# Passages between the stages of a fused transformer block: first loads, first moments and last stores moved across the barriers

## The chip, the cores and the metric

The kernel runs on one core of one Trainium2 chip. The metric is the device time of one execution, in microseconds (us). An engine here is one of TensorE (PE in the rows, with PEld for its weight loads), VectorE (DVE), ScalarE (ACT), GpSimd (POOL) and SyncE (SP, which issues every DMA of this kernel).

## The reference

The input x has shape (4, 64, 128, 128): four batches, 64 rows of channels, and images of 128 x 128. Cut to what matters:

```python
# convolutional block
t = ln_c(x).reshape(4, 64, 16384).transpose(0, 2, 1)   # normalised over the last axis
h = t @ w_embed                                        # 64 -> 128 channels
img = ln(h, g1, b1)
q, k, v = split(img @ w_qkv)
x1 = window_attention(first half of the heads, windows of 128 x 4) + depthwise 3x3 conv of v
x2 = window_attention(second half, windows of 4 x 128) + depthwise 3x3 conv of v
h = h + concat(x1, x2) @ w_proj + b_proj
h = h + gelu(ln(h, g2, b2) @ w_fc1 + b_fc1) @ w_fc2 + b_fc2
x = x + (h @ w_out).transpose(0, 2, 1).reshape(4, 64, 128, 128)
# mixture of experts, 8 experts of 128 x 128, two per token
t = x.reshape(4, 8192, 128)
x = t + sum over the top two of gate * (ln(t) @ expert_w[e] + expert_b[e])
```

## The kernel before

For each of the four batches the kernel runs three stages, A, B and C, and after the last batch one stage D for all of them.

- **Stage A** takes the batch in 32 pairs of row groups (`NP`). For each pair SP loads 128 KB twice into `xa` (`a_load`), DVE computes the moments (`x_moments`, L1071), POOL the reciprocal root (`x_rstd`, L1329), DVE normalises into `xan` (`normalise_x`, L1077), PE embeds (L587), DVE takes the moments of the embedding (`embedded_moments`), POOL finishes them, ACT normalises (L883), PE turns (L597), and ACT writes the image `imgT` (L891). `xan` is stored to a scratch in HBM as well (`a_store`).
- **Stage B** is the window attention, 64 windows a batch, in slots of a software pipeline: projections, scores, row maxima on DVE, exponentials on ACT, values, and the convolution on POOL. It reads `imgT` and writes `att`.
- **Stage C** takes 32 windows: it recomputes h from the scratch, adds the projected attention, and runs the norm, the MLP and the output product. SP loads the two inputs of a pair of windows (`c_load`, four DMAs) into `imgT` and stores a result pair of 128 KB twice (`c_store`). The last operation of a pair is DVE's L1189. Steps are software-pipelined over three windows: M, N and A of `c_step` are the oldest, the middle and the newest of them. `c_load`, `fc1` and `c_out` use the memory of the image.
- **Stage D** is the mixture of experts in 32 steps of eight tiles: SP loads 512 KB (`d_load`), DVE takes moments, POOL the root, ACT normalises (`norm`, L1004), PE turns (L845) and makes the logits, DVE gates, PE runs the experts, and ACT, DVE and POOL combine.

What sets the order around the change: each engine runs its own program in order and waits on semaphores. Between two stages stands a barrier, `phase_end`: every engine, SP too, drains and counts itself in, and none goes on before all five have. SP issues DMAs in program order; each issue of 128 KB takes about 0.6 us of its time. Stage A starts with an empty pipeline: DVE must take moments, wait for POOL, normalise, and do this three times before the first pair's embedding can be followed. Before a barrier at the end of C, SP issues its last store, then the eight loads for the next stage A, and waits until all stores have landed.

## Time and profile before

| what | us |
|---|---|
| median of three runs | 5743.07 |
| lowest and highest | 5742.52, 5744.57 |
| the profiled execution's own time | 5745.69 |
| its span (first to last instruction on the core) | 5743.5 |

The times of the trace are counted from the start of the span. Read from the first and the last work of each kind, the stages of the second batch stand at about 1276 to 1369 (A), 1369 to 2236 (B), 2236 to 2522 (C); the next batch's stage A follows. Stage D runs from about 5037 to the end. TensorE is busy for 5328.7 us of the span, VectorE for 4499.3, ScalarE for 3764.7, GpSimd for 3679.7, and the mean granted clock of TensorE is 0.955 of its full 2.4 GHz. A busy TensorE says little of how it is used, so the rows below look at what it waited for at the passages.

### The profile page before, as it was taken

Reading aid. Unit: us, or ns where it says so; the run is one execution under the profiler, and the core shown is the slowest. Engines: PE = TensorE matmul, PEld = TensorE weight load, DVE = VectorE, ACT = ScalarE, POOL = GpSimd, SP = SyncE. Lnnn points to the kernel's source line nnn. Section 1 sums busy time; section 2 is a strip of 40 time slices with the busy share of each in tenths; the row PEclk is TensorE's granted clock in tenths of the full one; section 3 lists DMA queues with packets and bytes.
Section 4 is the critical chain, followed back from the end, with each engine's and each line's share of the span. In section 5 each row is a group of like instructions: output and inputs, shape, how many; then the busy total and the mean of one; then the engine's idle time right before and its main releaser. Section 6 shows DMA issues by size and latency. Waiting matters only on the chain.

```text
span 5743.5 us, 112540 instructions
## 1 busy us (share of the span) xinstructions
PE 5328.7 (93%) x31662; PEld 1894.0 (33%) x31662; DVE 4499.3 (78%) x11445; ACT 3764.7 (66%) x8149; POOL 3679.7 (64%) x6550
## 2 busy tenths in 40 slices
PE   5999998987999998978999998969999999978888
PEld 3222222433222223443222223442222223434443
DVE  6999997557999996567999995568999984567777
ACT  5777886326777885346778884356778873356666
POOL 5888885126888883136888882147888871157777
PEclk6999999997999999987999999978999999989999
DMA  3222221112222221121222221121222211111111
GB/s 73 42 43 42 42 42 42 44 51 57 42 42 42 42 42 42 44 68 41 42 42 42 42 42 43 45 66 41 43 42 42 43 36 50 39 51 52 48 48 44
DMA packets 330230, 262.75 MB, mean 46 GB/s; under 512 B 89744, under 2 KB 288208, under 8 KB 329680
## 3 DMA queue, kind: packets, MB, share of 16 engines
q1 hardware_dynamic: 329680, 256.35, 19.3%
q8 instruction: 231, 3.78, 0.3%
q14 instruction: 319, 2.61, 0.2%
HBM read 69.39 MB, written 50.33 MB: 21 GB/s over the span
## 4 chain that ended last, share of the span: by engine, by line
PE 79%; DVE 8%; ACT 4%; issue 3%; POOL 3%; SPq 1%; DMA 1%; DVEq 0%; POOLq 0%; ACTq 0%
PE ps L675 18%; PE ps L632 11%; PE ps L646 8%; PE ps L638 8%; PE ps L765 8%; PE ps L781 5%; PE ps L683 5%; PE ps L689 3%; PE ps L718 3%; PE ps L789 2%; PE ps L790 2%; DVE stat L1061 2%; PE ps L727 2%; ACT work L1004 1%; PE ps L825 1%
## 5 line engine op out<-in xcount | busy, mean ns | idle before, releaser
L1116 DVE TENSOR_REDUCE mx<-ps 128x1 f32<-128x512 f32 x4096 | 2601.2, 684 | 256.8 <-PE ps L646 246.2
L915 ACT ACTIVATE work<-ps 128x512 f32<-128x512 f32 x4096 | 2228.8, 599 | 677.7 <-PE ps L638 657.6
L646 PE MATMUL ps<-work 64*128 64x512 f16 x4096 | 1577.0, 389 | 38.7 <-DMA work<-parts 31.3
L632 PE MATMUL ps<-work 64*128 64x512 f16 x4096 | 1234.2, 382 | 5.0 <-issue 4.4
L638 PE MATMUL ps<-work 64*128 64x512 f16 x4096 | 1216.7, 378 | 0.0
L1407 POOL TENSOR_TENSOR cv_acc<-cv_acc,cv_tmp 128x192 f32<-128x192 f32 (+1 forms) x1792 | 1128.6, 630 | 0.0
L1401 POOL TENSOR_SCALAR cv_tmp<-vT,cw 128x192 f32<-128x192 f32 (+1 forms) x2048 | 899.8, 443 | 319.9 <-POOL cv_acc L1407 319.9
L675 PE MATMUL ps<-work,vaug 128*20 128x512 f32 x8192 | 1080.5, 599 | 18.9 <-ACT o_sb L927 10.5
L978 ACT ACTIVATE work<-ps,cols 128x512 f32<-128x512 f32 x512 | 351.9, 688 | 757.9 <-PE ps L765 754.5
L1316 POOL TENSOR_TENSOR lnr<-mv,konst 128x4 f32<-128x4 f32 (+1 forms) x224 | 45.8, 204 | 1049.3 <-DVE mv L1066 1049.3
L632 PEld LDWEIGHTS ps<-work 64*128 64x128 f16 x4096 | 234.4, 94 | 1179.3 <-ACT work L915 867.2
L825 PE MATMUL ps<-work,att 128*128 128x512 f32 x1024 | 482.6, 605 | 74.7 <-ACT imgT L992 63.9
L646 PEld LDWEIGHTS ps<-work 64*128 64x128 f16 x4096 | 379.7, 93 | 437.5 <-DVE mx L1116 226.3
L765 PE MATMUL ps<-imgT 128*128 128x512 f32 x1024 | 483.3, 594 | 3.6 <-DVE imgT L1184 3.6
L992 ACT ACTIVATE imgT<-ps,work 128x128 f32<-128x128 f32 x1024 | 287.8, 369 | 154.5 <-PE ps L825 154.5
L638 PEld LDWEIGHTS ps<-work 64*128 64x128 f16 x4096 | 383.3, 95 | 2.9 <-issue 1.0
L1061 DVE BATCH_NORM_STATS2 stat<-ps 128x6 f32<-128x128 f32 x1024 | 220.1, 283 | 145.4 <-PE ps L798 129.2
L1395 POOL TENSOR_SCALAR cv_acc<-vT,cw,cb 128x256 f32<-128x256 f32 x256 | 141.5, 553 | 277.3 <-ACT mxb L943 244.7
L1370 POOL TENSOR_TENSOR parts<-qk_sb,parts 128x512 f16<-128x512 f32 x256 | 296.5, 1158 | 20.5
L683 PE MATMUL ps<-imgT,wqk 128*128 128x512 f32 x512 | 299.3, 669 | 4.5 <-ACTq L345 3.6
L1318 POOL TENSOR_TENSOR lnr<-lnr,konst 128x4 f32<-128x4 f32 (+1 forms) x224 | 286.6, 1279 | 17.6 <-POOL lnr L1316 0.2
L825 PEld LDWEIGHTS ps<-work,att 128*128 128x128 f32 x1024 | 180.3, 190 | 331.9 <-issue 243.5
(132 smaller groups left out, 7008.8 us busy)
## 6 DMA issues: line engine op xcount, KB each, us to landing
work<-parts SPq DMA_DIRECT2D x4096, 32.0 KB, 2.0
work<-in_x SPq DMA_DIRECT2D x128, 128.0 KB, 2.7
xn_scratch<-work SPq DMA_DIRECT2D x128, 128.0 KB, 2.4
imgT<-xn_scratch SPq DMA_DIRECT2D x128, 128.0 KB, 2.7
imgT<-in_x SPq DMA_DIRECT2D x128, 128.0 KB, 2.7
x_scratch<-imgT SPq DMA_DIRECT2D x128, 128.0 KB, 2.3
att<-x_scratch SPq DMA_DIRECT2D x32, 512.0 KB, 4.0
out<-work SPq DMA_DIRECT2D x32, 512.0 KB, 3.2
```

Source lines behind the costliest of these rows:

```text
L632: pe.matmul(a_bank(n), kcat[rows, t.T.q, h, P * i:P * i + P], qcat[rows, t.T.q, h, :], start=True, stop=False, tile_position=(HALF * odd, ...
L638: pe.matmul(a_bank(n), units[rows, :], qmax[rows, t.T.q % 2, h, :], start=False, stop=True, tile_position=(HALF * odd, 0), skip_group_chec ...
L646: pe.matmul(v_bank(n), qcat[rows, win.q, mh, P * mi:P * mi + P], kcat[rows, win.q, mh, :], start=True, stop=True, tile_position=(HALF * od ...
L675: mm = pe.matmul(O[32 * j:32 * j + VW, :], vaug[:, win.v, 2 * (g % 2) + g // 2, j, :], probs[:, (U * n + NH * g + j) % PROBS, :], start=(g ...
L683: pe.matmul(a_bank(n), wqk[:, t.P.branch, :], qk_view(t.P), start=True, stop=True).then_inc(s_af, 1)
L765: pe.matmul(CF[f % 2], fc1[:, P * f:P * f + P], c_mT[:, M.k % 2, :], start=True, stop=True) \
L825: mm = pe.matmul(DY[t % 2][:, h, :], d_xT[:, cur.k, t, :], d_ew[:, 4 * h:4 * h + 4, :].rearrange("p e n -> p (e n)"), start=True, stop=True)
L915: act.activation(probs[:, (U * t.nT + u) % PROBS, :], a_bank(n), ACT.Exp).then_inc(s_ae, 1)
L978: act.activation(c_g[:, M.k % 4, f, :], CF[f % 2], ACT.Gelu, bias=BF1[f]).then_inc(c_gl, 1)
L1116: dve.tensor_reduce(mx[:, win.q % 2, odd, 0, unit:unit + 1], v_bank(n), AX.X, ALU.max, negate=True) \
L1401: pool.tensor_scalar(tmp[n % 2][cut], src, wgt, 0.0, ALU.mult, ALU.add).then_inc(s_cvc, 1)
L1407: pool.tensor_tensor(acc[cut], acc[cut], tmp[(n - 1) % 2][cut], ALU.add).then_inc(s_cvc, 1)
```

## The change

Four things move, and no arithmetic is added or left out.

1. **B to C.** SP asks for `fc1` and the first four `c_load`s in the last slot of B in which a window is scored, after the last read of the image by the projection of v, in place of after the barrier.
2. **C to A.** SP asks for the next batch's four `a_load`s at the start of C, in place of at its end. The last step of C on DVE has, ahead of its last L1189, the function `first_x`: moments of pair 0, then twice a normalisation and the next moments. POOL makes three `x_rstd` after its part of C. `xan` and its small tiles get other addresses so that C doesn't overwrite them.
3. **C to D.** The expert weights are loaded at the start of the last C, the first four `d_load`s in its later part; DVE takes the moments of steps 0 and 1 ahead of its last L1189, POOL makes their roots, and ACT normalises step 0, all ahead of the barrier.
4. **Stores.** SP no longer waits for the stores of C at the barrier, and the last of them, for pair 31, is issued behind it. In the stage that follows POOL waits for all of them before its memsets of the image's edge, and ACT before its first write of the image; before D, SP waits.

The diff, cut to its core:

```diff
 SP, stage B
+                    if t.T and not t.R:
+                        sp.wait_ge(s_af, filled(a_no["v", t.nT]))
+                        sp.dma_start(fc1, w_fc1).then_inc(s_fc, DMA)
+                        for q in range(4):
+                            c_load(q, q)
 SP, stage C
                 phase_end(sp, b * 3 + 2)
-                sp.dma_start(fc1, w_fc1).then_inc(s_fc, DMA)
+                if b > 0:
+                    stores_landed(b)
+                if b + 1 < B:
+                    for i in range(A_X):
+                        a_load((b + 1) * NP + i)
+                else:
+                    load_expert_weights()
...
-                for q in range(4):
-                    c_load(q, q)
                 with sp.Fori(0, NP // 4 - 1) as it:
...
-                for q in range(4):
+                if b + 1 == B:
+                    sp.wait_ge(c_h, b * NW + 2 * G8)
+                    for q in range(4):
+                        d_load(q, q)
+                for q in range(3):
                     c_store(NP - 4 + q, q)
-                if b + 1 < B:
-                    for i in range(A_X):
-                        a_load((b + 1) * NP + i)
-                for q in range(2):
-                    sp.wait_ge(c_st[q], (b + 1) * (2 * DMA * NP // 2) + DMA)
-                    settle(sp)
                 phase_end(sp, b * 3 + 3)
+                c_store(NP - 1, 3)
 DVE
+            def first_x(n):
+
+                x_moments(n)
+                for i in range(2):
+                    normalise_x(n + i)
+                    x_moments(n + i + 1)
+            first_x(0)
             for b in range(B):
...
                     if M and M.k % 2 == 1:
                         q = M.k // 2
+                        if not N and b + 1 < B:
+                            first_x((b + 1) * NP)
+                        if not N and b + 1 == B:
+                            d_moments(Step(0, 0, 4))
+                            d_moments(Step(0, 1, 4))
                         dve.wait_ge(c_y, b * NP + M.half + 3)
 ACT
                 stages(act, NW, 8, 3, c_step)
+                if b + 1 == B:
+                    for h in range(2):
+                        norm(Step(0, 0, 4), h)
                 phase_end(act, b * 3 + 3)
 POOL
+            for n in range(3):
+                x_rstd(n)
             for b in range(B):
+                if b > 0:
+                    for q in range(2):
+                        pool.wait_ge(c_st[q], b * (2 * DMA * NP // 2) + DMA)
+                        settle(pool)
                 pool.memset(imgT[:, 0:EDGE + ROW], 0.0)
...
                 stages(pool, NW, 8, 3, c_step)
+                if b + 1 < B:
+                    for i in range(3):
+                        x_rstd((b + 1) * NP + i)
+                else:
+                    pool.wait_ge(c_nm, B * NW + 1)
+                    for k in range(2):
+                        d_rstd(Step(0, k, 4))
                 phase_end(pool, b * 3 + 3)
```

VectorE at the passage from C to A, before. L1189 is the last work of C; the barrier stands behind it.

```order
L1184 TENSOR_SCALAR imgT<-ps,cols 128x512
L1189 SCALAR_TENSOR_TENSOR imgT<-ps,b2o,imgT 128x512
L1061 BN_STATS work<-work 128x6 x4
L1066 BN_AGGR work<-work 128x2 x4
L1084 TENSOR_SCALAR work<-work 128x128 x4
L1061 BN_STATS work<-work 128x6 x4
L1066 BN_AGGR work<-work 128x2 x4
```

The same place in the changed kernel, whose L1216, L1226, L1080, L1085 and L1099 are the lines 1184, 1189, 1061, 1066 and 1084 of before. The barrier stands behind L1226.

```order
L1216 TENSOR_SCALAR imgT<-ps,cols 128x512
L1080 BN_STATS work<-work 128x6 x4
L1085 BN_AGGR work<-work 128x2 x4
L1099 TENSOR_SCALAR work<-work 128x128 x4
L1080 BN_STATS work<-work 128x6 x4
L1085 BN_AGGR work<-work 128x2 x4
L1099 TENSOR_SCALAR work<-work 128x128 x4
L1080 BN_STATS work<-work 128x6 x4
L1085 BN_AGGR work<-work 128x2 x4
L1226 SCALAR_TENSOR_TENSOR imgT<-ps,b2o,imgT 128x512
L1099 TENSOR_SCALAR work<-work 128x128 x4
```

Three moments and two normalisations have gone ahead of the last work of C; the third normalisation is the first work behind the barrier.

SyncE around the start of the first C, before. The last `mxb` issue belongs to the last windows of B, and the barrier stands behind it.

```order
L499 DMA work<-mxb 2x8x128 x4
L506 DMA imgT<-in_L_conv_w_fc 128x512
L511 DMA imgT<-xn_scratch 64x512
L511 DMA imgT<-in_x 64x512
```

The end of the same stretch in the changed kernel, where the barrier stands ahead of L452; the 17 issues into `imgT` are ahead of it.

```order
L496 DMA imgT<-xn_scratch 64x512
L496 DMA imgT<-in_x 64x512
L452 DMA work<-in_x 64x512 x8
L551 UNCONDITIONAL_BRANCH
```

The loads of C have gone ahead of the barrier, and the eight loads of the next A stand at the start of C.

VectorE at the passage from C to D in the changed kernel; L1226 is again the last work of C and L1251 the first of the gating.

```order
L1216 TENSOR_SCALAR imgT<-ps,cols 128x512
L1080 BN_STATS stat<-att 128x6 x8
L1085 BN_AGGR mv<-stat 128x2 x8
L1080 BN_STATS stat<-att 128x6 x8
L1085 BN_AGGR mv<-stat 128x2 x8
L1226 SCALAR_TENSOR_TENSOR imgT<-ps,b2o,imgT 128x512
L1251 TENSOR_TENSOR work<-ps,work 128x64
```

The moments of two steps, which stood behind the barrier, stand ahead of the last work of C.

## Rows read from the trace of the kernel before

**Rows 1.** The page, busy time of each engine, share of the span, instructions.
```profile
PE 5328.7 (93%) x31662; PEld 1894.0 (33%) x31662; DVE 4499.3 (78%) x11445; ACT 3764.7 (66%) x8149; POOL 3679.7 (64%) x6550
```

**Rows 2.** Timeline of TensorE: start, length, work, idle before it with releaser.
```profile
119.74 1.03 PE L646 MATMUL ps<-work 64*128 64x512 f16 x3 [7.64 <-DMA work<-parts]
...
984.12 2.05 PE L789 MATMUL ps<-imgT,wemb 128*128 128x512 f32 x2 [6.22 <-DMA imgT<-in_x]
...
4753.78 2.04 PE L789 MATMUL ps<-imgT,wemb 128*128 128x512 f32 x2 [6.30 <-DMA imgT<-in_x]
...
3789.79 2.08 PE L587 MATMUL ps<-wemb,work 64*128 64x128 f32 x16 [11.95 <-DVE work L1084]
...
5054.46 1.94 PE L845 MATMUL ps<-ident,work 128*128 128x128 f32 x8 [21.04 <-ACT work L1004]
```

**Rows 3.** Chain of waits, second passage B to C: start, length, what.
```profile
2234.91 0.80 DVEq L345
...
2235.73 0.02 SPq L340
...
2238.05 2.84 DMA imgT<-in_x
...
2240.99 2.04 PE ps L789 x2
2243.03 1.72 PE ps L790 x2
```

**Rows 4.** Timeline of SyncE's DMA issues, the last of that stage B.
```profile
2201.90 13.42 SPq L499 DMA_DIRECT2D work<-mxb  x4
```

**Rows 5.** Same passage: stretch, busy time by engine, granted clock (PEclk), DMA share, GB/s.
```profile
2234.00:2236.00 2.00, 0.41 (x2) 0.20 (x2) 1.05 (x3) 0.00 (x0) 0.00 (x0) 0.92 0.00 0
...
2246.00:2248.00 2.00, 2.00 (x6) 1.16 (x5) 1.12 (x7) 0.00 (x0) 0.00 (x0) 0.50 0.59 183
...
2254.00:2256.00 2.00, 2.00 (x3) 0.66 (x2) 1.02 (x5) 0.00 (x0) 1.42 (x3) 0.50 0.00 0
```

**Rows 6.** Timeline of all engines, second passage C to A.
```profile
2511.73 0.81 DVE L1184 TENSOR_SCALAR imgT<-ps,cols 128x512 f32<-128x512 f32 x1 [2.28 <-PE ps L807]
...
2521.04 0.75 DVE L1189 SCALAR_TENSOR_TENSOR imgT<-ps,b2o,imgT 128x512 f32<-128x512 f32 x1 [8.49 <-PE ps L781]
2523.03 5.07 SPq L452 DMA_DIRECT2D work<-in_x  x8
...
2528.74 0.87 DVE L1061 BATCH_NORM_STATS2 work<-work 128x6 f32<-128x128 f32 x4 [6.95 <-SPq L345]
2528.83 0.53 POOL L1326 MEMSET imgT<- 128x512 f32 x1
...
2530.50 1.01 POOL L1336 TENSOR_TENSOR work<-work,konst 128x4 f32<-128x4 f32 x1
2531.55 1.12 DVE L1084 TENSOR_SCALAR work<-work 128x128 f32<-128x128 f32 x4 [1.41 <-POOL work L1336]
...
2543.90 1.08 DVE L1084 TENSOR_SCALAR work<-work 128x128 f32<-128x128 f32 x4
```

**Rows 7.** Timeline of all engines, passage C to D.
```profile
5033.47 0.75 DVE L1189 SCALAR_TENSOR_TENSOR imgT<-ps,b2o,imgT 128x512 f32<-128x512 f32 x1 [8.49 <-PE ps L781]
...
5046.14 1.65 DVE L1061 BATCH_NORM_STATS2 stat<-att 128x6 f32<-128x128 f32 x8 [8.06 <-issue]
...
5048.94 1.64 POOL L1318 TENSOR_TENSOR lnr<-lnr,konst 128x8 f32<-128x8 f32 x1
...
5051.18 3.19 ACT L1004 ACTIVATE work<-att,lnr 128x128 f32<-128x128 f32 x8 [21.48 <-POOL lnr L1322]
```

**Rows 8.** The page, DMA issues: times, KB each, median us to landing.
```profile
x_scratch<-imgT SPq DMA_DIRECT2D x128, 128.0 KB, 2.3
```

**Rows 9.** Line L541 (the loads of stage D), time from issue to landing.
```profile
DMA to landing us min/median/max: 3.9/4.0/7.1
```

**Rows 10.** Start of the first stage B, columns as in rows 5.
```profile
145.00:150.00 5.00, 5.00 (x32) 1.14 (x31) 3.10 (x6) 3.11 (x7) 2.88 (x4) 0.83 0.23 47
```

More of the change, by code:

```diff
@@ L472, in _, with c_load @@
                 phase_end(sp, b * 3 + 1)
-                def slot(t):
+                def c_load(p, q):
+                    for w in range(2):
+                        for dst, src in ((c_xn, xn_d), (c_x, x_rows)):
+                            sp.dma_start(dst[C0 * w:C0 * w + C0, q, :],
+                                         src[bass.ds(b * C0, C0), bass.ds((2 * p + w) * SS, SS), :]
+                                         .rearrange("c y m -> c (y m)")).then_inc(c_ld[q], DMA)
+                def slot(t):
+                    if t.T and not t.R:
[3 more added lines that the diff above has]
+                            c_load(q, q)
                     if t.P:
@@ L872, in _, with norm @@
             act.wait_ge(s_we, 8 * DMA)
+            def norm(new, h):
+                q = new.k % 2
+                if h == 0:
+                    act.wait_ge(d_rs, new.i + 3)
+                    act.wait_ge(d_tr, 2 * new.i + 1)
+                for t in range(4 * h, 4 * h + 4):
+                    a = act.activation(d_xl[:, t, :], d_x[:, new.k, t, :], ACT.Identity,
+                                       bias=lnr[:, q, 3, t:t + 1], scale=lnr[:, q, 1, t:t + 1])
+                if h == 1:
+                    a.then_inc(d_nm, 1)
             for b in range(B):
@@ L888, in store_image @@
                     n = b * NP + i
+                    if i == 0 and b > 0:
+                        for q in range(2):
+                            act.wait_ge(c_st[q], b * (2 * DMA * NP // 2) + DMA)
+                            settle(act)
                     for h in range(2):
@@ L1014, in d_step @@
                             .then_inc(d_bc, 1)
-                if new:
-                    norm(0)
+                if new and nxt:
+                    norm(new, 0)
                 if cur:
                     scale([0])
-                if new:
-                    norm(1)
+                if new and nxt:
+                    norm(new, 1)
                 if cur:
@@ L1295, in d_step @@
                         gating(nxt, (0, 1, 3, 4).index(t))
-                    if t == 5 and newest:
-                        q = newest.k % 2
-                        dve.wait_ge(d_ld[newest.k], DMA * newest.fill)
-                        dve.wait_ge(d_rs, newest.i + 1)
-                        moments([d_x[:, newest.k, i, :] for i in range(G8)], q, d_bn, d_mv, newest.i)
+                    if t == 5 and newest and nxt:
+                        d_moments(newest)
             stages(dve, STEPS, 4, 4, d_step)
```

137 lines of the change are left out of this document (64 added, 73 removed).

## The prediction

> **What bounds the kernel now.** I read the page first. TensorE is busy for 93% of the span [rows 1], so only the rest of its time can go, unless its own work gets faster, and the change takes no matmul away. Next I took TensorE's timeline and looked for every idle stretch over one microsecond. Besides small gaps inside stage A and stage D they stand at the passages [rows 2]: 6.2 to 6.3 us from B to C (four times, 984 is the first), about 11.9 us from C to A (three times; 3789 is the last), 21.0 us from C to D (once), and 7.6 us from A to B (four times), which the change leaves alone. That is some 82 us of visible idle time at the passages that are touched. It is not the bound on the gain, since stage A begins with an empty pipeline in which VectorE, not TensorE, sets the pace. So for each passage I follow the engine that ends last.
>
> **B to C, four times.** The chain of waits shows the last write to `att` draining on VectorE until 2235.71, SP passing the barrier at 2235.73, and then only loading: the fourth `c_load` lands at 2240.90 and the first matmul of C stands at 2240.99 [rows 3]. In the changed kernel the 17 issues (fc1 and sixteen loads) come after SP's last `mxb` issue, which is over by 2215.3 [rows 4]. Eight issues of this size took 5.07 us [rows 6], so 17 take 10.8 us and end near 2226, and a load of C lands 2.8 us after its issue [rows 3]. All lie under the tail of B with 7 us in hand; cover missing, each microsecond of lateness would come back one for one. What is late next is the barrier. At the passage from C to A VectorE starts 0.64 us after SP's last issue has ended, and two waits and the count-in of SP lie in that [rows 6]; for the crossing alone I take 0.2, so TensorE starts near 2235.95 in place of 2240.99. That is 5.04 us, 20.2 for four. SP is then busy for 5.1 us at the start of C with eight `a_load`s (or the eleven loads of the expert weights in the last batch); nothing waits for SP there until the first pair's result, three windows into the stage. VectorE's memset for the experts, 0.5 us, stands in the 3.8 us in which TensorE makes the first h [rows 3]. Both cost nothing.
>
> **TensorE's clock at that passage.** The two products of the first h took 2.04 and 1.72 us for two matmuls each [rows 3], at the lower level of 1.2 GHz: the granted clock was falling at 2234 to 2236, where TensorE was 20% busy, still 0.50 at 2246 to 2248, and 0.50 again at 2254 to 2256 [rows 5]. Starting 5 us earlier, the same work meets the clock just as it falls, so the first products again run mostly at the lower level. The bounds: if all 3.8 us of the first h and the 2 us stretch at 2254 ran at 2.4 GHz, half their time, some 3 us, would be saved at each passage, 4.1 with the turn between them. If the rise comes later by as long as one of the low stretches shown, 1.5 us is lost. I take 0.8, near the middle: the clock rises while the first h is being finished and the turn after it is quicker, and the later low stretch stays. That is 3.2 us for four.
>
> **C to A, three times.** Before [rows 6]: VectorE ends the last c_mT at 2512.54 and idles 8.49 us until its last L1189 (2521.04 to 2521.79). SP then issues the last store and eight `a_load`s; the last of these ends at 2528.10, and this and not the landing of the stores releases the barrier. VectorE's first moments start at 2528.74, POOL's power ends at 2531.51, the normalisation starts at 2531.55: 2.81 us from moments to normalisation, 1.04 to the next moments, so 3.85 a round. The fourth normalisation, the first that follows an embedding's moments, stands at 2543.90. From there VectorE is the pace of stage A, and a shift of this point is a shift of the whole stage, its end and the next B. This is the point to compute.
>
> After: `first_x` starts at 2512.6, since its loads landed some 280 us before and POOL has been idle. Two rounds of 3.85 and a last moments of about 1.4 end at 2521.7. L1189 follows, 0.7 us later than before, and ends at 2522.45. POOL's third root ends 1.4 us after the third moments, at 2523.05 (its power alone takes 1.01 [rows 6]). So POOL is the last at the barrier and VectorE and TensorE start near 2523.3, 9.4 us earlier than TensorE's first matmul before. Then two paths run to the fourth normalisation. VectorE's own: the third normalisation 1.04, moments 1.4, the embedding's moments 2.4 (they stand between moments and normalisation before as well), so 2528.1. POOL's: SP issues the last store of C behind the barrier, two issues of 0.6 us each, it lands 2.3 us later [rows 8], near 2526.8; only then POOL does its memsets, about 0.85 with the small ones beside the 0.53 [rows 6], and the fourth root, 1.3. It ends at 2529.0. POOL ends last, and the new wait on the stores costs 0.9 us. The fourth normalisation stands near 2529.1 in place of 2543.9: 14.8 us, 44.4 for three. SP must also get the first `a_store` down before that normalisation: issued behind the store, it lands near 2528.1, just in time. Bounds: 15.8 if the store's landing is hidden, 12.5 if landing and handshakes each take 1 us or so more.
>
> The first batch has the same order of work but its loads stand where they stood; POOL's memsets move into a time when it waits. I take 0 there.
>
> **C to D, once.** Before [rows 7]: the last L1189 ends at 5034.22. The store lands, weights and tiles are loaded, moments start at 5046.14, the root follows, ACT's normalisation takes 3.19 us from 5051.18, and TensorE turns at 5054.46 [rows 2]. After: VectorE has the same 8.49 us of idle time, from about 5025.0. From the first moments to ACT's start it takes 5.04 us (5046.14 to 5051.18), of which the moments, 1.65 for the statistics and their aggregation, are about 2.5 and POOL's root with its power of 1.64 the other half. So both moments are done by 5030.0, the roots by 5030.1 and 5032.6, and ACT's normalisation runs from there until 5033.3. All lie ahead of the end of L1189, with 0.9 us in hand on ACT; if it were late, the barrier would move by as much. TensorE turns near 5034.5: 19.9 us. From there the same chain follows, logits, gating, the first experts. TensorE was busy until 5033.4 and starts again 1 us later instead of 21, so the turn of 1.94 us and perhaps the logits run at the higher clock. Bounds 0 and 4 us, I take 1.3: the turn certainly, the logits partly.
>
> **Sum.** 44.4 + 20.2 + 19.9 + 3.2 + 1.3 = 89.0 us. The profiled execution took 5745.69 us, 2.2 more than its span, and so would take 5656.7; the median of the three runs was 2.6 us below it, 5743.07. Forecast 5654.
>
> **Rivals.**
>
> *The clock stays up at B to C.* The pause shrinks from 6.2 us to 1.1. If the granted clock no longer falls, the saving is the 4.1 us above and not 0.8, 13 us more for four: 5641. For it: C's first h is dense work that follows almost at once. Against: the fall at 2234 to 2236 began while TensorE still had work there, and the stretch before it is unchanged. The Trainium skill, page "TensorE: Matmul & The Clock Gate", section "What's actually happening", says that "the default state is throttled, and activity releases the throttle"; by that rule the nearly closed pause speaks for this rival. In this trace the rule agrees with the low first products of every C, but the fall also came at 20% activity and not only after the pause. Chance 0.12.
>
> *The last store holds stage A.* POOL's memsets and with them all roots wait for a store issued behind the barrier, next to the `a_store`s and `a_load`s. Stores land in 2.3 us where little else is in flight [rows 8]; the longest landing of a transfer among others in flight was 7.1 us [rows 9]. With that, each C to A gives 4.8 us back, 14 in all: 5668. Chance 0.09.
>
> *The barrier does not move.* If something in the tail waits for work behind it (POOL's root for a load that SP has queued behind its last stores), the first moments only trade places. SP's order puts the eight loads at the start of C, which speaks against it. Only B to C and half of C to D would remain: about 5710. Chance 0.03.
>
> *Slower than before.* At the start of each B TensorE runs at 1.2 GHz, from 119.7 [rows 2] until about 147 in the first one (0.83 on average over 145 to 150 [rows 10]). The start of B is preceded by a stage A whose phase against the clock is new. If the low clock lasted longer, each microsecond of dense work would cost half of it. To eat 89 us and lose 11 more it takes 200 us more at the low clock, 50 at each start. That is the point from which it decides, twice what is there now: 5757. Nothing at the end of A changes, so chance 0.02.
>
> The forecast itself has 0.74. Its own bounds are 5646 to 5662: 3 x 1.5 us at C to A, 3 to 4 at the clocks. The range 5640 to 5670 takes in the first two rivals and leaves out 0.05 and some of each tail. What this kernel's measurement can tell from no change is about 0.2%, 11 us: faster 0.97, same 0.01, slower 0.02.
>
> **What would show it.** B to C: the first matmul of C about 1 us after the last of B, no load before it, and the granted clock in the 10 us behind it. C to A: the first embedding right behind the barrier, POOL as its last arrival, the memsets about 3.5 us behind it and waiting for a DMA, and the fourth normalisation of the next batch 16.6 us after the end of the last c_mT, where it was 31.4. C to D: the turn within 0.5 us of the end of the last L1189. The prediction is wrong if stage C gets longer (its tail has new work on VectorE), if stage A's rhythm behind the passage changes, or if a start of B stays longer at 1.2 GHz.

## The result, and the profile after

| | before | after |
|---|---|---|
| median, four runs each, us | 5743.60 | 5656.44 |
| lowest to highest, us | 5742.52 to 5744.57 | 5655.14 to 5657.33 |
| the profiled execution and its span, us | 5745.69, 5743.5 | 5655.14, 5653.0 |
| mean granted clock of TensorE | 0.955 | 0.966 |

The ratio is 0.9849, with a 95% interval of 0.9837 to 0.9861. The forecast was 5654 with a range of 5640 to 5670, so it was 2.4 us off. Two terms of its sum, those of the clock, were wrong, and two others were a little too small. The profile shows which.

The busy time of the engines in the page of the changed kernel answers to [rows 1]:

```profile
PE 5304.4 (94%) x31662; PEld 1880.7 (33%) x31662; DVE 4498.1 (80%) x11445; ACT 3764.8 (67%) x8149; POOL 3679.8 (65%) x6550
```

No engine has an instruction more or less. What went is time in which they waited. TensorE's timeline at the same places as [rows 2]; the columns are start, length, work, and idle time before with what ended it:

```profile
117.44 1.03 PE L657 MATMUL ps<-work 64*128 64x512 f16 x3 [8.49 <-DMA work<-parts]
...
975.28 1.19 PE L800 MATMUL ps<-imgT,wemb 128*128 128x512 f32 x1 [1.24 <-DVEq L345]
...
4682.09 1.19 PE L800 MATMUL ps<-imgT,wemb 128*128 128x512 f32 x1 [1.24 <-DVEq L345]
...
3729.25 3.08 PE L598 MATMUL ps<-wemb,work 64*128 64x128 f32 x28 [2.23 <-POOLq L345]
...
4963.12 1.06 PE L856 MATMUL ps<-ident,work 128*128 128x128 f32 x8 [1.15 <-DVEq L345]
```

The wait at B to C is 1.24 us and not 6.2, at C to A 2.2 and not 11.9, at C to D 1.15 and not 21.0. All three end at the barrier (L345) now, and not with a load, VectorE's normalisation or ACT's. Set against the prediction, with the starts of these rows and their like at the other passages:

| stretch | predicted | measured |
|---|---|---|
| start to the first scores of the first B | 0 | 2.3 |
| first scores of a B to first matmul of its C, four | 20.2 | 21.6 |
| first matmul of a C to first scores of the next B, three | 44.4 + 2.4 (clock) | 47.8 |
| first matmul of the last C to the first turn of D | 19.9 + 0.8 (clock) | 19.65 |
| first turn of D to the end | 1.3 (clock) | -0.8 |
| sum | 89.0 | 90.5 |

**B to C.** SyncE's timeline around the passage:

```profile
2190.32 0.40 SPq L503 DMA_DIRECT2D imgT<-in_L_conv_w_fc  x1
...
2201.16 0.60 SPq L496 DMA_DIRECT2D imgT<-in_x  x1
2210.91 4.94 SPq L452 DMA_DIRECT2D work<-in_x  x8
```

The 17 issues take 11.4 us (10.8 predicted) and end 9 us ahead of the barrier. The eight `a_load`s behind it delay nobody. Four passages give 4 x (6.25 - 1.24) = 20.0 us of idle time.

The granted clock there (stretch, its length, busy time of PE, PEld, DVE, ACT and POOL, clock, DMA share, GB/s) answers to [rows 5]:

```profile
2208.00:2210.00 2.00, 0.82 (x6) 0.37 (x4) 0.92 (x3) 0.00 (x0) 0.00 (x0) 1.00 0.00 0
2212.00:2214.00 2.00, 2.00 (x4) 0.62 (x2) 0.00 (x0) 0.30 (x1) 0.00 (x0) 0.50 0.62 183
2214.00:2216.00 2.00, 1.16 (x6) 0.69 (x6) 0.76 (x2) 0.00 (x0) 0.00 (x0) 0.98 0.69 208
2220.00:2222.00 2.00, 0.54 (x3) 0.54 (x4) 1.41 (x4) 0.00 (x0) 0.00 (x0) 0.72 0.00 0
2222.00:2224.00 2.00, 2.00 (x8) 1.56 (x7) 1.24 (x9) 0.00 (x0) 0.00 (x0) 0.50 0.00 0
```

The clock still falls at the passage, rises as the first h ends, and falls a second time in the pause ahead of the second turn. The turns (L798 before, L809 after) of the first and the second h, before:

```profile
2245.58 1.12 PE L798 MATMUL ps<-ident,imgT 128*128 128x128 f32 x4 [0.84 <-DVE imgT L1178]
...
2252.21 0.66 PE L798 MATMUL ps<-ident,imgT 128*128 128x128 f32 x4 [2.42 <-DVE imgT L1178]
```

and after:

```profile
2215.30 0.66 PE L809 MATMUL ps<-ident,imgT 128*128 128x128 f32 x4 [0.84 <-DVE imgT L1210]
...
2221.46 1.12 PE L809 MATMUL ps<-ident,imgT 128*128 128x128 f32 x4 [3.79 <-DVE imgT L1210]
```

One turn got 0.46 us quicker, the next as much slower. The second h between them (L789, L790) took 3.3 us before and 1.9 after, but the wait behind it grew from 2.42 to 3.79 us: the second turn waits for VectorE, and what TensorE gained went into that wait. Where the clock falls isn't fixed by the kernel. In a second profile of the same changed kernel, the first of the four passages has both turns at 0.66 us.

**C to A.** All engines, second passage, to be laid beside [rows 6]:

```profile
2481.42 0.81 DVE L1216 TENSOR_SCALAR imgT<-ps,cols 128x512 f32<-128x512 f32 x1 [2.28 <-PE ps L818]
...
2491.13 0.72 DVE L1226 SCALAR_TENSOR_TENSOR imgT<-ps,b2o,imgT 128x512 f32<-128x512 f32 x1
...
2491.57 1.01 POOL L1363 TENSOR_TENSOR work<-work,konst 128x4 f32<-128x4 f32 x1
2492.82 1.11 SPq L547 DMA_DIRECT2D x_scratch<-imgT  x2
2492.90 1.11 DVE L1099 TENSOR_SCALAR work<-work 128x128 f32<-128x128 f32 x4 [1.05 <-POOLq L345]
...
2496.39 0.21 POOL L1377 MEMSET imgT<- 128x136 f32 x1 [3.81 <-DMA x_scratch<-imgT]
...
2497.45 1.01 POOL L1363 TENSOR_TENSOR work<-work,konst 128x4 f32<-128x4 f32 x1
...
2498.50 1.11 DVE L1099 TENSOR_SCALAR work<-work 128x128 f32<-128x128 f32 x4 [0.82 <-POOL work L1363]
```

c_mT (the last L1216) ends at 2482.23. POOL is the last at the barrier, its memsets (L1377) stand 3.5 us behind it and wait for the store, and VectorE's last row above, the fourth normalisation, waits 0.82 us for POOL's root. This is the wait that the prediction computed, 0.9 us. The fourth normalisation comes 16.27 us after c_mT, predicted 16.6, before 31.36. At the other two passages it is 15.69 and 15.73, with waits for POOL of 0.27 and 0.31 us.

**C to D**, all engines, the counterpart of [rows 7]:

```profile
4953.44 1.63 DVE L1080 BATCH_NORM_STATS2 stat<-att 128x6 f32<-128x128 f32 x8
...
4958.53 3.19 ACT L892 ACTIVATE work<-att,lnr 128x128 f32<-128x128 f32 x8 [0.28 <-POOL lnr L1355]
...
4962.02 0.75 DVE L1226 SCALAR_TENSOR_TENSOR imgT<-ps,b2o,imgT 128x512 f32<-128x512 f32 x1 [3.82 <-PE ps L792]
```

ACT ends its normalisation 1.05 us ahead of L1226's end (0.9 predicted), and the turn of D follows that end by 0.35 us.

### The profile page after: what moved, and what is told of

It is laid out like the page before. It is cut to its first block, busy times and chain, and to the rows that moved or that the text cites. A ratio compares the mean times of both kernels' runs of the same rounds, so it can differ in the third digit from the quotient of the medians.

```text
span 5653.0 us, 112553 instructions
## 1 busy us (share of the span) xinstructions
PE 5304.4 (94%) x31662; PEld 1880.7 (33%) x31662; DVE 4498.1 (80%) x11445; ACT 3764.8 (67%) x8149; POOL 3679.8 (65%) x6550
## 4 chain that ended last, share of the span: by engine, by line
PE 80%; DVE 8%; ACT 4%; issue 3%; POOL 3%; SPq 1%; DMA 0%; DVEq 0%; POOLq 0%; ACTq 0%
PE ps L686 18%; PE ps L643 12%; PE ps L657 8%; PE ps L649 8%; PE ps L776 7%; PE ps L694 5%; PE ps L792 5%; PE ps L700 3%; PE ps L729 3%; PE ps L800 2%; PE ps L801 2%; PE ps L738 2%; DVE stat L1080 1%; PE ps L836 1%; ACT work L892 1%
## 5 line engine op out<-in xcount | busy, mean ns | idle before, releaser
L1080 DVE BATCH_NORM_STATS2 stat<-ps 128x6 f32<-128x128 f32 x1024 | 219.8, 282 | 144.0 <-PE ps L809 129.6
```

## Experiments

No edit below changes what is computed, except that fillers, where they stand, add matmuls whose results nobody reads. Every time is set against the kernel before, measured together with it. Its medians lay at 5743.6, 5744.3, 5747.6, 5746.8 and 5745.0 us in the five series, so two kernels of different series are compared by what each saves and not by their times. "The fourth normalisation" is always counted from the end of the last c_mT to its start, at the three C to A passages in turn.

### The three passages, one at a time

Each of these kernels is the one before with one part of the change in it; the diffs are those of the change.

**B to C alone**

```diff
 SP, stage B, last scored slot (the kernel before, else as it was)
+                        sp.dma_start(fc1, w_fc1).then_inc(s_fc, DMA)
+                        for q in range(4):
+                            c_load(q, q)
...
```

> The kernel before with the first part alone: fc1 and the first four loads of C are asked for in the tail of B. Theory (each passage is worth what the walk over the rows gave): TensorE's pause at each B to C falls from 6.2 us to 1.2, 5.0 us each and 20 for four; with at most 1 us each from the clock the time is 5719 to 5724, centre 5722. Rival (the clock stays up): 4 us more each, near 5706. Rival (the parts overlap, so that one alone gives what all give together): under 5700.

Measured: 5723.34 us against 5744.28, 20.9 less, ratio 0.9964 (0.9950 to 0.9979). The wait ahead of C is 1.24 us at 2229.25 and at the other three passages, as the theory had it; the rivals, near 5706 and under 5700, are excluded.

**C to A alone**, with its stores

```diff
 the kernel before, with parts 2 and 4 of the change
+                        if not N and b + 1 < B:
+                            first_x((b + 1) * NP)
...
```

> The kernel before with the second part and, for the passages to A alone, the store behind the barrier; the loads of C and the passage to D are as before. Theory: VectorE's fourth normalisation comes 16.3 us after its last c_mT in place of 31.4, 15.1 us at each of three passages, so 45 us and 5698. Rival (only the 9.4 us at the barrier count, the rest is taken back inside stage A): 28 us, 5715.

Measured: 5700.56, 43.7 less, ratio 0.9924 (0.9907 to 0.9940). The fourth normalisation comes at 16.59, 16.26 and 15.72 us; a gain of 28 us, the rival, is excluded.

**C to D alone**

```diff
 the kernel before, with part 3 of the change
+                        if not N and b + 1 == B:
+                            d_moments(Step(0, 0, 4))
+                            d_moments(Step(0, 1, 4))
...
```

> The kernel before with the third part alone; B to C and C to A are as before, with their stores waited for. Theory: the first turn of D comes 0.35 us after the last L1226 in place of 20.2 after the last L1189, and the steps behind it keep their length, so 19.9 us and 5724, with a loss of up to 1 us inside D as in the changed kernel. Rival (the start of D is paced by what follows, the logits and the gating, so that part comes back): 5730 or more.

Measured: 5722.65, 21.6 less, ratio 0.9961 (0.9947 to 0.9975). In its trace the first turn of D comes 9.6 us after the last c_mT, 19.9 sooner than before; the other 1.7 is within the scatter, as its five runs lie between 5719.8 and 5726.1. The three parts alone give 20.9 + 43.7 + 21.6 = 86.2 us, the whole change 87.2. The parts add up as far as such runs can tell: none hides much of another or feeds on it.

### What at C to A gives the gain

**Stores waited for at the barrier again**

```diff
-                for q in range(3):
+                for q in range(4):
                     c_store(NP - 4 + q, q)
+                stores_landed(b + 1)
                 phase_end(sp, b * 3 + 3)
-                c_store(NP - 1, 3)
```

> The changed kernel with its fourth part undone: the last store is issued and all have landed ahead of the barrier; all other parts stay. Theory: the barrier waits for the store's issue, 1.1 us, and its landing, 2.35, behind the last L1226, but POOL no longer waits behind the barrier; the fourth normalisation comes 2.0 us later at each of three passages to A, the first turn of D 3.1 us later, so 9 us more than the changed kernel: 5665. Rival (POOL waits for the same landing either way, so the place of the wait does not matter for A): 3 us more, 5659.5.

Measured: 5666.86, 77.4 less, ratio 0.9865 (0.9849 to 0.9882). Timeline of all engines of this kernel:

```profile
2497.43 1.11 SPq L547 DMA_DIRECT2D x_scratch<-imgT  x2
2500.58 1.11 SPq L458 DMA_DIRECT2D xn_scratch<-work  x2
2500.69 1.24 DVE L1099 TENSOR_SCALAR work<-work 128x128 f32<-128x128 f32 x4 [3.35 <-SPq L345]
```

The store's landing, 3.15 us from its issue to SyncE's next, now holds all engines. The fourth normalisation comes at 17.8 us, three times, against 16.3, 15.7 and 15.7. That is 5.6 us, and the first logits of D, which come 3.9 us later, make the rest. So of the 87 us, not waiting for stores is worth about 10 by the times and 9.5 by the trace. The rival of 3 us is excluded.

**Early loads only, no moments or normalisation in the tail of C**

```diff
 DVE
-                        if not N and b + 1 < B:
-                            first_x((b + 1) * NP)
 POOL
-                if b + 1 < B:
-                    for i in range(3):
-                        x_rstd((b + 1) * NP + i)
-                else:
+                if b + 1 == B:
```

> The changed kernel with the loads of the next A asked for early and the stores behind the barrier, but with the first moments and normalisations behind the barrier as before. Theory: the barrier comes at the end of the last L1226, which is 0.7 us earlier, but three rounds of 3.85 us stand behind it again; the fourth normalisation comes 24.7 us after the last c_mT (16.3 in the changed kernel, 31.4 before), so 8.4 us more at each of three passages, 25 in all: 5681. Rival (the eight load issues ahead of the barrier were most of the price): near 5660.

Measured: 5686.69 against 5747.57, 60.9 less, ratio 0.9893 (0.9878 to 0.9908). The changed kernel, run again in this series, saved 87.6, so the work in the tail is worth 26.7 us of the three passages. VectorE's timeline:

```profile
2504.86 0.87 DVE L1080 BATCH_NORM_STATS2 work<-work 128x6 f32<-128x128 f32 x4 [0.33 <-DVEq L345]
...
2520.28 0.82 DVE L1099 TENSOR_SCALAR work<-work 128x128 f32<-128x128 f32 x3
```

VectorE starts only 0.33 us behind L1226, yet its fourth normalisation comes at 25.0 us. In the changed kernel the same work stands in the wait of 8.49 us that VectorE had ahead of L1189 [rows 6], and the fourth normalisation comes 8.7 to 9.3 us sooner than here. So of some 44 us at C to A, loads and stores out of the barrier's way give about 17 and the work in VectorE's wait gives 27. By the fourth normalisation it is 3 x 6.4 = 19 and again 27, of the 47 us that it moved in all.

**The same kernel again**

> The changed kernel once more, for the parts of the difference that the change does not touch. Theory (the 2.3 us that the first stage A and its passage to B were shorter by are a matter of where the clock's steps fall, not of the change): the first matmul of the first B stands anywhere between 117 and 120 us, and the starts of the four B stages differ from the first execution by up to 2 us each, with a total within 3 us of 5656. Rival (the change shortens the first A): it stands at 117.4 again, within 0.3.

Measured: 5659.94, ratio 0.9846 (0.9830 to 0.9861). That is 3.5 us more than the first time, but the kernel before took 4.0 more in this series too. Its first scores stand at 119.63 us, those of the first profile at 117.44 and before at 119.74. In the profiles of all other kernels of this document they stand between 119.4 and 119.8. So the 2.3 us that the first batch seemed to give belong to no part of the change, but to one execution. This profile's span is 5657.0, so that the 90.5 us of the table would be 86.5 with it.

### The two paths to the fourth normalisation

**Root ahead of the wait for the stores**, on GpSimd

```diff
-                if b > 0:
-                    for q in range(2):
-                        pool.wait_ge(c_st[q], b * (2 * DMA * NP // 2) + DMA)
-                        settle(pool)
-                pool.memset(imgT[:, 0:EDGE + ROW], 0.0)
...
                         x_rstd(b * NP + i + 3)
                     embedded_rstd(i)
+                    if i == 0:
+                        if b > 0:
+                            for q in range(2):
+                                pool.wait_ge(c_st[q], b * (2 * DMA * NP // 2) + DMA)
+                                settle(pool)
+                        pool.memset(imgT[:, 0:EDGE + ROW], 0.0)
```

The other two memsets of the edge move with them.

> The changed kernel; POOL waits for the stores and clears the image's edge behind its fourth x_rstd and the first embedded_rstd, not ahead of them. Theory (POOL's wait for the store and its memsets hold VectorE's fourth normalisation by 0.8 us at each passage to A): that wait is gone, 2.5 us less in all, 5654. Rival (another pace-setter, SyncE's store of xan or its loads, holds it at the same place): no change, 5656.4.

Measured: 5657.99 against 5747.57, 89.6 less, ratio 0.9845 (0.9832 to 0.9859). Against the changed kernel's 87.6 in the same series that is too close to call, so the trace decides. GpSimd's root ends at 2502.00 in it, 1.6 us ahead, but VectorE's timeline reads:

```profile
2503.62 0.60 DVE L1099 TENSOR_SCALAR work<-work 128x128 f32<-128x128 f32 x2 [0.63 <-DMA xn_scratch<-work]
```

The fourth normalisation comes at 15.96, 16.08 and 15.35 us: 0.3 later than in the changed kernel at the first passage, 0.2 and 0.4 sooner at the others. At the third it no longer waits for anything. At the first two a second path was nearly as long: the landing of the first `a_store`, queued on SyncE behind the last store of C. The prediction had computed it as "just in time".

**Root and first store both out of the way.** Same edit, and on SyncE:

```diff
-                    a_store(b * NP + i)
+                    if b == 0 or i > 0:
+                        a_store(b * NP + i)
...
+                if b + 1 < B:
+                    a_store((b + 1) * NP)
                 phase_end(sp, b * 3 + 3)
                 c_store(NP - 1, 3)
```

> GpSimd makes the fourth root ahead of its wait for the stores and its memsets, and SyncE issues the first store of the next stage A ahead of the barrier. With the root alone moved, the fourth normalisation came 16.0 us after the last c_mT, as in the changed kernel, and waited 0.5 to 0.6 us for the landing of that first store. Theory (two paths end within a microsecond of each other, the root behind the store of C and the landing of the first store of A): with both out of the way the fourth normalisation stands at VectorE's own pace, about 15.4 us after c_mT, 0.3 to 0.9 us sooner at each of three passages, 1 to 2.5 us in all, too little for the timing and to be read in the trace. Rival (something else ends there as well, the loads of x behind the two more stores of SyncE): no change in that distance, or a new wait for an a_load right behind it.

Measured: 5657.57 against 5746.77, 89.2 less, ratio 0.9846 (0.9832 to 0.9859). Timeline of this kernel at the second passage, c_mT ending at 2484.69:

```profile
2488.55 1.11 SPq L458 DMA_DIRECT2D xn_scratch<-work  x2
...
2500.05 1.08 DVE L1102 TENSOR_SCALAR work<-work 128x128 f32<-128x128 f32 x4
```

No wait stands ahead of the normalisation any more. It comes at 15.34, 15.36 and 15.34 us, VectorE's own pace. Over the three passages that is 1.7 us less than in the changed kernel; the timing can't show it, the trace does, and the three values now agree.

### TensorE's clock at B to C

Could the clock be held up through the passage, and what is that worth? The fillers are fp32 matmuls of 128x256 into banks that nobody reads at that time. The diff is against the changed kernel; `where` is one of these banks.

```diff
+            def fill(where, n):
+                for _ in range(n):
+                    pe.matmul(where[:, 0:2 * P], ident, wqk, start=True, stop=True)
 stage B, slot without new scores
+                            fill(bank[0], 2)
                             turn_out(t)
+                            fill(bank[0], 3)
                             turn_back(t)
+                            fill(bank[0], 4)
 stage C, second window
                         pe.wait_ge(c_hs, n + 2)
+                            fill(bank[7], 12)
```

```profile
2222.86 1.10 PE L810 MATMUL ps<-imgT,wemb 128*128 128x512 f32 x2 [0.41 <-PEq L345]
...
2231.83 7.13 PE L589 MATMUL ps<-wqk,ident 128*128 128x256 f32 x24 [3.79 <-DVE imgT L1222]
```

The first h ran at the higher clock (1.10 us, not 2.05). But the twelve fillers of C stood behind the wait that they were meant to fill, and held the second turn back by 7 us, four times. Those in B were too long as well: TensorE became the last at the barrier (PEq). The expectation had counted 0.21 us for each filler; each is two records in the trace and takes 0.46 us or more. The run shows that the clock can be held over the passage, and fails as a version by where its fillers are and how long.

**Fitted fillers**: one, one and two in B, six in C, these ahead of the wait. The diff is against the kernel with the first fillers.

```diff
-                            fill(bank[0], 2)
+                            fill(bank[0], 1)
                             turn_out(t)
-                            fill(bank[0], 3)
+                            fill(bank[0], 1)
                             turn_back(t)
-                            fill(bank[0], 4)
+                            fill(bank[0], 2)
 ...
+                            fill(bank[7], 6)
                         pe.wait_ge(c_hs, n + 2)
-                            fill(bank[7], 12)
```

> The matmuls that fill TensorE's waits, cut to the waits' lengths: one, one and two (0.43 us each) in the three waits at the end of B, and six in the wait of 3.8 us of the second h of C, now ahead of the wait for VectorE and not behind it. They write banks that nothing reads. Theory A (the price of the low clock there is what the rival of the prediction took, up to 4.1 us a passage): first h 1.65 us shorter as before, the two turns and the third h 1.4 us shorter, c_mT's end 2.5 to 3 us nearer to the start of C, 10 to 12 us in all. Theory B (TensorE isn't the pace of the start of C: in the changed kernel 10 us less low clock there shortened C by only 0.3 us): only the first h counts, 1.2 to 1.7 us a passage, 5 to 7 us in all, and the wait for VectorE before the second turn stays as long as it was, whatever the clock.

Measured: 5653.89 against 5746.77, 92.9 less, ratio 0.9839 (0.9825 to 0.9852). TensorE's timeline:

```profile
2210.61 1.03 PE L589 MATMUL ps<-wqk,ident 128*128 128x256 f32 x4
2212.05 1.10 PE L810 MATMUL ps<-imgT,wemb 128*128 128x512 f32 x2 [0.41 <-DVEq L345]
...
2217.06 2.75 PE L589 MATMUL ps<-wqk,ident 128*128 128x256 f32 x12
2221.02 0.66 PE L821 MATMUL ps<-ident,imgT 128*128 128x128 f32 x4 [1.21 <-DVE imgT L1222]
```

and its granted clock, columns as above, behind the second turn, where the changed kernel had 0.50:

```profile
2222.00:2224.00 2.00, 1.86 (x6) 0.55 (x5) 1.68 (x9) 0.00 (x0) 0.71 (x2) 1.00 0.00 0
```

The cause is mostly that of theory B: the first h gave 1.5 to 1.6 us a passage and the second turn less than 0.5, and that turn still waits for VectorE. The size lies between the two theories: 8.0 us over the four ways through C, and 5.3 more saved than by the changed kernel.

**Fillers at the end of B only**, the six in C taken out:

```diff
-                            fill(bank[7], 6)
```

> Only the fillers at the end of B (one, one and two), none in the wait of 3.8 us of the second h. With both sets, the way from the first matmul of C to the end of the last c_mT was 269.3 us, against 271.3 in the changed kernel. Theory (two parts: the first h at 2.4 GHz gives 1.65 us; the turn of the second h, 1.12 or 0.66 us long, gives 0.46 only if the wait ahead of it is filled too): first h 1.10 and 1.02 us, the granted clock falls in the wait of 3.8 us, the second turn takes about 1.1 us, and the way is 269.8 us: 1.5 us less than in the changed kernel at each passage, 6 us in all. Rival (the clock that has stayed up at the passage holds through the next wait as well, so the fillers in C were useless): the turn takes 0.66 us and the way is 269.3. Second rival (the fillers of B delay the passage by what they give): the time from the first matmuls of B to the first of C, 870 us, grows by over 1 us and the total doesn't fall.

Measured: 5652.78 against 5744.98, 92.2 less, ratio 0.9841 (0.9827 to 0.9854). TensorE's timeline:

```profile
2213.11 1.10 PE L810 MATMUL ps<-imgT,wemb 128*128 128x512 f32 x2 [0.41 <-DVEq L345]
...
2222.07 0.66 PE L819 MATMUL ps<-ident,imgT 128*128 128x128 f32 x4 [3.79 <-DVE imgT L1220]
```

Its granted clock, columns as above:

```profile
2219.00:2221.00 2.00, 0.00 (x0) 0.00 (x0) 1.01 (x4) 0.00 (x0) 0.80 (x3) 1.00 0.15 49
...
2223.00:2225.00 2.00, 2.00 (x5) 0.87 (x4) 1.73 (x9) 0.00 (x0) 0.66 (x2) 0.60 0.00 0
```

My theory here fell and the first rival held: the second turn took 0.66 us although the wait of 3.79 us ahead of it was left empty. The fillers of C were useless. The clock did fall behind that turn, over the third h, and this cost nothing: the way is no longer than with both sets. The second rival fell too. From the first scores of B to the first product of C it is 859.1 us on average, against 858.4 and 859.0 in the two profiles of the changed kernel. The ways from the first matmul of the second C, in us:

| | first turn | second turn | end of the last c_mT |
|---|---|---|---|
| before | 4.59 | 11.22 | 271.56 |
| changed | 4.34 | 10.50 | 271.27 |
| fillers in B and C | 2.80 | 8.97 | 269.32 |
| fillers in B only | 2.80 | 8.96 | 269.14 |

The change took 0.3 us off the way at this passage, the fillers of B another 2.1. Why do two kernels that save 8 us at the C stages gain only 5 over the changed one? In the profiles of both, the fourth normalisation came late at some passages: at 15.72, 17.43 and 17.10 us with both sets, at 15.67, 17.58 and 15.69 with the fillers of B alone. GpSimd's timeline of the latter:

```profile
2497.72 0.21 POOL L1387 MEMSET imgT<- 128x136 f32 x1 [5.13 <-DMA x_scratch<-imgT]
```

The wait for the last store of C, 3.3 to 3.8 us long in the changed kernel's three passages, was 5.1 here. This is the prediction's rival of the held store, at three of the six passages and with 1.2 to 1.4 us more than in the changed kernel in place of 4.8. It accounts for 2.5 of the 2.7 us that the kernel with both sets lacks (8.0 less 5.3), and for 1.2 of the 4.0 of the other (8.6 less 4.6); the rest of those, and what makes a store land later in some passages, was not settled.

**Fitted fillers and the two edits of GpSimd and SyncE together**

```diff
 GpSimd as in the kernel with the root moved
 SyncE
-                    a_store(b * NP + i)
+                    if b == 0 or i > 0:
+                        a_store(b * NP + i)
...
+                if b + 1 < B:
+                    a_store((b + 1) * NP)
                 phase_end(sp, b * 3 + 3)
 TensorE as with fitted fillers
+                            fill(bank[0], 1)
                             turn_out(t)
+                            fill(bank[0], 1)
                             turn_back(t)
+                            fill(bank[0], 2)
...
+                            fill(bank[7], 6)
                         pe.wait_ge(c_hs, n + 2)
```

> Both edits together: the fastest version, if each gives what its theory says. The two lie at different passages, so their effects add: 6 to 9 us below the changed kernel by the lower theory for the fillers, 11 to 14 by the higher, near 5648 or 5643 on this scale. If the fillers cost at the end of B what they give at the start of C, it is the changed kernel's time within 2 us.

Measured: 5649.63 (five runs, 5649.07 to 5649.86) against 5746.77, 97.1 less, ratio 0.9831 (0.9818 to 0.9845). The fourth normalisation comes at 15.36, 15.37 and 15.35 us. Against the kernel with the two edits and no fillers, measured together with it, it is 7.9 us faster: 4 x 2.0, what the way through C says. So the fillers cost nothing that shows at the end of B. It is the fastest version found, 9.5 to 10 us below the changed kernel by what each saves, between the 6 to 9 and the 11 to 14 expected.

## Why the prediction was right, and where it was wrong

- **B to C, idle time.** Right. 5.01 us a passage against 5.04, and 20.9 us for this part alone.
- **Clock at B to C, 3.2 us.** Wrong. The four ways from C's first matmul to its last c_mT add up to 1086.0 us against 1086.6, a gain of 0.6 in place of 3.2. The step that failed is "the clock rises while the first h is being finished and the turn after it is quicker, and the later low stretch stays". The first half is what happened. The later low stretch didn't stay: it came onto the second turn, which before ran at the higher clock (0.66 us) and after at the lower (1.12). And what TensorE gained on the second h it spent waiting for VectorE. In the seven profiles of this case with the short wait and no fillers the four ways add up to 1084.6 to 1086.7 us, in the three with the long wait to 1086.6 to 1087.4: 1.3 us less on average, where 3.2 had been put.
- **C to A, 44.4 us.** The path was right: POOL last at the barrier, memsets waiting for the store, the fourth normalisation held by POOL's root. Its size was 0.75 us a passage too small, since the store landed sooner than computed: POOL's memsets began 13.58, 14.16 and 13.61 us after the last c_mT, where the sum had 14.26. The sum took both issues, 1.2 us, and then the landing time of [rows 8], which counts from the start of an issue, not from its end. The fourth normalisations came 15.69, 15.09 and 15.87 us sooner, 46.7 in all. Another 0.8 is the three Cs, and 0.3 stays unexplained, within what stages vary.
- **C to D, 19.9 us.** Right. From the last c_mT to the first turn of D it is 9.59 us, before 29.49. The 19.65 of the table has the fourth way through C in it, which was 0.25 longer.
- **Clock at D, 1.3 us.** Wrong. The first turn took 1.06 us in place of 1.94 as said, and the second logits came 1.1 us sooner behind it, but the gain is lost within 33 us. TensorE's timeline of before and after, at the third turn and a product of the experts behind it:

```profile
5081.74 1.04 PE L845 MATMUL ps<-ident,work 128*128 128x128 f32 x8
...
5086.60 1.98 PE L825 MATMUL ps<-work,att 128*128 128x512 f32 x4 [0.39 <-DVE imgT L1283]
```

```profile
4989.81 1.04 PE L856 MATMUL ps<-ident,work 128*128 128x128 f32 x8
...
4995.25 1.98 PE L836 MATMUL ps<-work,att 128*128 128x512 f32 x4 [0.49 <-DVE imgT L1319]
```

  From the first turn it is 27.28 and 26.69 us to the one, 32.14 and 32.13 to the other. Half of the gain went as the clock rose later behind the turn: the sixteen products ahead of the third turn took 9.4 us before and 9.9 after. The granted clock 20 to 24 us behind it, before and after:

```profile
5074.00:5078.00 4.00, 4.00 (x9) 1.64 (x8) 1.77 (x8) 3.07 (x11) 0.00 (x0) 0.80 0.00 0
```

```profile
4983.00:4987.00 4.00, 4.00 (x7) 1.70 (x7) 2.34 (x10) 3.03 (x10) 0.00 (x0) 0.66 0.00 0
```

  The other half was paid back as waits for VectorE: its third group of L1283 and L1319 starts 26.78 and 26.77 us behind the first turn. The 0.8 us that D was longer in this profile is within what D varies by: from the first turn to the end it was 688.3 to 690.0 us in the eleven profiles of this case that have this part of the change, 689.0 on average, and 689.1 in the three that lack it.
- **The first batch, 0.** Right by the second profile; the 2.3 us of the first belong to that execution.

The misses against this profile were -2.6 and -2.1 us for the clocks, +2.3 for the fourth normalisations, +1.4 for the stretches B to C (their idle time is 0.2 short of the 20.2, the four Bs themselves were 1.6 shorter), +2.3 for the first batch, and 0.3 left over. They make the 1.5 us between 89.0 and 90.5 and mostly cancel. That the total came so close is in part luck: a sum that lands close is no proof of its terms.

Of the rivals, the clock that stays up didn't occur in the two profiles of the changed kernel. It can occur without fillers: in two other profiles, with the stores waited for and with the root moved, the first product of the last C took 1.10 us behind a wait of 1.24, and the first turn came 2.80 us after it. That is two passages of the 28 with this wait and no fillers, against all of the 16 with fillers. Its price of 4.1 us was too high. The stretches that it names, 3.8, 2.0 and 1.12 us, give 3.5 at half their time, and with fillers in B and C, which held the clock at 1.00 over all of this passage, the way got 2.2 us shorter than before (271.56 to 269.32). The Trainium skill, page "TensorE: Matmul & The Clock Gate", section "What's actually happening", has it that activity is what releases the throttle. The fillers' rows agree: TensorE waited 0.41 us ahead of C instead of 1.24, and the first product took 1.10 us in place of 2.05. The barrier that does not move is excluded by the rows and by the sums of the three parts. Slower starts of B didn't occur; the four stages B took 868.3 to 870.2 us from their first product to C's (869.9 to 871.3 in the second profile), against 874.6 to 875.8 before, which is the shorter passage. The store that holds stage A occurred in small: the fourth normalisation waited for POOL's root at every passage, up to 0.82 us in the changed kernel, up to 1.16 with C to A alone.

## What to carry to other kernels

Follow each passage to the first instruction that sets the pace of what comes after, here a normalisation three rounds into an empty pipeline, and compute every path that ends there: moving GpSimd's root helped at one passage of three, and at all three once the store that landed within a microsecond of it was moved too. Moving loads and stores past a barrier gave some 17 of the 44 us at C to A, and running the next stage's serial start in a wait of the last engine gave the other 27. A higher clock is worth only what reaches the engine that sets the pace. Here that was the first h and the turn behind the next wait, 2.0 us a passage, and nothing of the rest. Measure it with fillers that fit into the waits and stand ahead of the semaphore wait that they fill.

## What was not expected of the hardware

- With four small matmuls at the end of B, the granted clock was 1.00 in a stretch in which TensorE had no work at all, and fell to 0.60 four microseconds later, while it was busy for 2.00 of 2.00 us. The level follows what went before, so a row's busy share doesn't explain the clock of the same row.
- Six fp32 matmuls of 128x256 are 12 records and 2.75 us, 0.46 us each at 2.4 GHz; the 12 of the misplaced set are 24 records and 7.13 us, 0.59 each, and the granted clock was 0.55 and 0.60 in the first 4 us of them.
- The wait of GpSimd for the last two stores of 128 KB, issued right behind a barrier, was between 3.3 and 5.1 us long. The start of the second issue, some 0.8 us behind the barrier, and the page's median of 2.3 us to a landing account for the shortest; in the longest, the second of the two took 4.2 us to land.
